# Moving the query/key preparation and splitting the value matmuls in a one-core adaptive-layernorm transformer block

## The chip, the cores and the metric

The kernel runs on one core of one Trainium2 chip. The metric is the device time of one execution in microseconds (us); lower is better. The chip's engines are named PE (TensorE, with PEld its weight loads), DVE (VectorE), ACT (ScalarE), POOL (GpSimd) and SP (SyncE, which here only issues DMAs).

## The reference

16 batches of 256 tokens with 128 features pass one block: a modulated layernorm, attention with 16 heads of width 8 (softmax over 256 keys, no scaling of the energies), a gated residual, a second modulated layernorm, and a linear layer whose operands are quantised in blocks of 32 to FP6 values. Cut to what matters:

```python
mod = (_silu(L0_c) @ L0_wmod).reshape(16, 6, 1, -1)
sa, ca, ga, sb, cb, gb = (mod[:, i] for i in range(6))   # ga, gb pushed to |.| >= 0.25
h = _layernorm(x) * (1 + ca) + sa
x = x + ga * attn(h, W_qkv, b_qkv, W_out, b_out)
h = _layernorm(x) * (1 + cb) + sb
x = x + gb * mx_linear(h, weight, bias)                  # FP6 (E2M3) blocks of 32

def attn(x, W_qkv, b_qkv, W_out, b_out):
    q, k, v = split(x @ W_qkv + b_qkv)                   # (16, 256, 16 heads, 8)
    energy = einsum('bqhe,bkhe->bqhk', q, k)
    a = softmax(energy, axis=-1) / sqrt(128)
    return einsum('bihv,bvhd->bihd', a, v).reshape(16, 256, 128) @ W_out + b_out
```

## The kernel before

Each engine runs its own program, written out by hand; semaphores order them. All engines walk the same list of **steps** b = -4 ... 17, one for each batch, and each step has 16 **slots** s = 0 ... 15, one for each head. Nothing but this written order decides what an engine does next, and an engine that waits for a semaphore holds up everything behind it in its program.

**Attention scores are computed twice.** `scores1` (L794) gives queries by keys; DVE takes the negated row maximum of it (`maxima`, L684). `scores2` (L809) gives keys by queries with that maximum already subtracted, because the maximum rides along as one more row of the operand `q_rows`; ACT takes the exponential of it (L551) into `probs`. `scores1` runs 20 slots ahead of `scores2` (`LEAD`), so slot s of step b holds head s of batch b in `scores2` and head s+4 of batch b+1 in `scores1`; from slot 12 on, `scores1` is in batch b+2. `scores1` has 3 banks of PSUM (the matmul result memory), `scores2` has 2: PE waits in slot s for the maximum of slot s-3 and for the exponential of slot s-2.

**The other PE work hangs in certain slots**, between one slot's score matmuls and the next one's. Here it is called filler: `values` (L824, probabilities times values, four times a step, for four heads each), `transpose_hd` and `linear` (L890, L896) of batch b-2, `transpose_o`, `transpose_norm` and `project_out` (L868, L876, L882) of batch b-1, `project_v` (L845) and two `transpose_max` (L858, which turn the row maxima into a row) of batch b+1.

**The operands of the scores are made for two batches (a pair p) at a time**, in step b = 2p-3 (`pre_pair`), so in the odd steps 1, 3, ... 11 for p = 2 ... 7; p = 0 and 1 are made ahead of the loop's steady part. PE transposes the normalised input (`transpose_x`, L835), ACT saves it (`save_hT`, L524), PE projects q and then k into the one bank `ps_pre` (`project_qk`, L851), and ACT evicts each twice, in full and rounded to the matmul's reduced format (`save_qk`, L531 and L532). POOL subtracts the two to get the low part (`low_part`, L319). SP stores high and low parts to memory (`store_parts`, L358 and L363, 1 MB for q, 1 MB for k) and they are read back with another layout into `q_rows` and `k_rows` (`lay_out`, L330, four DMAs of 512 KB): half of them are issued by SP, half by ACT. `scores1` of the pair's first head waits for all four, on the semaphore `laid_out`; that is **slot 12 of step 2p-2**, the even step behind the one that makes the pair.

```python
def before_scores1(b, s):
    wait(pe, (max_done, 16 * b + s + 1 - P1_BANKS))
    if s == 0 and b % 2 == 0:
        wait(pe, (laid_out[b // 2 % RING], 64 * (b // 2 // RING + 1)))
```

`q_rows` and `k_rows` hold three pairs (`RING`). The maxima of a batch are put into `q_rows` by SP in two halves (`place_max`, L370, two DMAs each); `scores2` waits for them in slot 0 and slot 8. SP also loads the modulation rows of a batch (`load_modb`, L378) and stores the result (`store`, L383).

Steps with a pair to prepare are called odd here, steps without one even (13 and 15 have none either and are counted with the even ones).

## Time and profile before

| | |
|---|---|
| Time, median of 3 runs | 343.15 us (341.19, 343.15, 343.37) |
| The profiled execution's own time | 341.19 us |
| Its span, first to last instruction | 339.3 us |
| PE busy / DVE / ACT / POOL | 82% / 72% / 61% / 51% of the span |
| Granted PE clock, mean over the span | 0.923 of full speed |
| DMA moved | 43.81 MB |

The span is 1.9 us shorter than the time of the same execution. "Busy" says how long an engine had an instruction at work; the share of the span is a mean over a start, sixteen steps and a tail, which have different limits. In the rows of busy time by stretch, below, the columns are: start and end of the stretch, its length, the busy time of PE, PEld, DVE, ACT and POOL (number of instructions in brackets), the granted PE clock as a share of 2.4 GHz, the share of DMA time and GB/s. A step is counted from its first `scores2` matmul to that of the next step. In a timeline a row gives start, duration, engine and line; the ends of PE's rows overlap the next start by up to 0.07 us, so distances are taken from start to start.

### The profile page before, as it was taken

The page shows a single profiled execution, that of the slowest core. Times are in us where ns is not written, and L with a number is a line of the kernel's source. Part 1 is how long each engine was busy: PE and PEld are TensorE (multiplying, and loading weights), DVE is VectorE, ACT ScalarE, POOL GpSimd, SP SyncE. Part 2 cuts the span into 40 slices and gives each one's busy share as a digit, 9 for nine tenths or more (in the row PEclk, how much of TensorE's full clock was granted, in tenths as well). Part 3 has the DMA queues.
Part 4 walks back from the last instruction along what each step waited for, and adds up shares of the span by engine and source line. Part 5 has one row for each costly group of instructions (what it writes and reads, how often), then busy time and mean ns, then how long its engine had stood idle before and what let it go on. Part 6 is the DMA issues. An engine that isn't in the chain of part 4 may idle for free.

```text
span 339.3 us, 7143 instructions
## 1 busy us (share of the span) xinstructions
PE 279.7 (82%) x2506; PEld 171.2 (50%) x2506; DVE 243.4 (72%) x581; ACT 207.5 (61%) x404; POOL 174.5 (51%) x330
## 2 busy tenths in 40 slices
PE   0831886989999999999998899899989999999742
PEld 0310764545555555555655565556555656555421
DVE  6577775667897679767976797679768878872243
ACT  6262014577668667777677667776777776677510
POOL 5910122316665656566665657575757364645620
PEclk9975555899999999999999999999999999999985
DMA  4679189016911692169316931495149510100000
GB/s 150 199 269 226 35 288 236 9 36 251 251 50 34 265 244 59 35 256 209 103 33 238 214 114 36 192 223 150 36 175 237 152 37 18 35 20 17 2 15 15
DMA packets 23970, 43.81 MB, mean 129 GB/s; under 512 B 2144, under 2 KB 7408, under 8 KB 23936
## 3 DMA queue, kind: packets, MB, share of 16 engines
q1 hardware_dynamic: 20128, 36.03, 35.0%
q10 hardware_dynamic: 3808, 7.34, 9.0%
q8 instruction: 20, 0.33, 0.4%
q14 instruction: 14, 0.11, 0.1%
HBM read 23.93 MB, written 18.91 MB: 126 GB/s over the span
## 4 chain that ended last, share of the span: by engine, by line
PE 55%; ACT 12%; issue 10%; DVE 9%; DMA 9%; POOL 4%; SPq 1%; ACTq 0%; DVEq 0%; POOLq 0%
PE ps_o L824 16%; PE ps_p L794 15%; PE ps_p L809 7%; ACT probs L551 5%; PE ps_pre L851 4%; DVE neg_max L684 3%; DMA parts_dram<-qk_parts 3%; PE ps_post L882 3%; PE ps_pre L845 3%; DMA k_rows<-parts_dram 3%; ACT qk_full_sb L531 2%; ACT qk_parts L532 2%; DMA q_rows<-maxT 2%; PE ps_post L890 2%; PE ps_pre L858 2%
## 5 line engine op out<-in xcount | busy, mean ns | idle before, releaser
L684 DVE TENSOR_REDUCE neg_max<-ps_p 128x2 f32<-128x512 f32 x256 | 165.4, 683 | 49.0 <-PE ps_p L794 48.0
L551 ACT ACTIVATE probs<-ps_p 128x512 f32<-128x512 f32 x256 | 146.2, 596 | 77.5 <-PE ps_p L809 73.8
L809 PE MATMUL ps_p<-q_rows,k_rows 64*128 64x256 f32 x512 | 117.1, 327 | 13.9 <-ACT probs L551 9.7
L794 PE MATMUL ps_p<-k_rows,q_rows 62*128 62x256 f32 x512 | 119.9, 339 | 8.1 <-DMA k_rows<-parts_dram 8.1
L794 PEld LDWEIGHTS ps_p<-k_rows,q_rows 62*128 62x128 f32 x512 | 79.4, 198 | 48.0 <-DVE neg_max L684 22.5
L809 PEld LDWEIGHTS ps_p<-q_rows,k_rows 64*128 64x128 f32 x512 | 74.3, 189 | 24.6 <-ACT probs L551 18.2
L824 PE MATMUL ps_o<-probs,v_aug 128*32 128x256 f32 x1024 | 69.4, 389 | 0.9 <-ACT probs L551 0.9
L429 POOL CAST max_parts<-neg_max 128x16 fp32r<-128x16 f32 x32 | 6.3, 196 | 74.3 <-DVE neg_max L684 74.3
L824 PEld LDWEIGHTS ps_o<-probs,v_aug 128*32 128x32 f32 x1024 | 26.9, 110 | 21.0 <-ACT probs L551 1.4
L448 POOL TENSOR_TENSOR rstd<-ve,minus_half 128x2 f32<-128x2 f32 x16 | 11.3, 704 | 35.1 <-DVE ve L609 35.1
L319 POOL TENSOR_TENSOR qk_parts<-qk_full_sb,qk_parts 128x512 fp32r<-128x512 f32 x14 | 17.7, 1266 | 17.0 <-ACT qk_parts L532 17.0
L851 PE MATMUL ps_pre<-hT,wqkv_sb 128*128 128x512 f32 x28 | 17.5, 709 | 9.2 <-ACT hT L524 5.8
L704 DVE TENSOR_TENSOR x<-ps_post,x_res 128x256 f32<-128x256 f32 x16 | 6.7, 420 | 15.5 <-PE ps_post L882 15.5
L537 ACT ACTIVATE v_aug<-ps_pre 128x256 f32<-128x256 f32 x16 | 6.1, 383 | 16.2 <-PE ps_pre L845 16.0
L543 ACT ACTIVATE maxT<-ps_pre 16x256 fp32r<-16x256 f32 x32 | 11.4, 357 | 6.0 <-DMA parts_dram<-qk_parts 5.4
L441 POOL TENSOR_SCALAR xhat<-x_all,nm,rstd 128x128 f32<-128x128 f32 x32 | 14.4, 461 | 0.8
L296 POOL TENSOR_SCALAR xh<-x,nm,rstd 128x128 f32<-128x128 f32 x30 | 13.1, 448 | 1.6
L438 POOL TENSOR_TENSOR rstd<-ve,minus_half 128x4 f32<-128x4 f32 x8 | 8.2, 1019 | 11.0 <-DVE ve L609 10.9
L311 POOL TENSOR_TENSOR hq<-h,rs 128x256 fp8e4<-128x256 f32 x15 | 9.2, 616 | 8.8 <-DVE rs L730 8.8
L882 PE MATMUL ps_post<-wout_b,onT 128*128 128x128 f32 x64 | 11.4, 301 | 2.6 <-ACT onT L555 2.6
L882 PEld LDWEIGHTS ps_post<-wout_b,onT 128*128 128x128 f32 x64 | 8.3, 190 | 9.4 <-ACT onT L555 5.7
L896 PE MATMUL ps_post<-wf_b,hdT 128*128 128x128 f32 x64 | 11.3, 301 | 2.0 <-ACT hdT L555 1.9
(104 smaller groups left out, 354.4 us busy)
## 6 DMA issues: line engine op xcount, KB each, us to landing
parts_dram<-qk_parts SPq DMA_DIRECT2D x8, 1024.0 KB, 4.4
parts_dram<-qk_parts SPq DMA_DIRECT2D x16, 512.0 KB, 3.8
q_rows<-parts_dram SPq DMA_DIRECT2D x9, 512.0 KB, 5.1
k_rows<-parts_dram SPq DMA_DIRECT2D x9, 512.0 KB, 9.1
modb<-mod_rows_dram SPq DMA_DIRECT2D x16, 256.0 KB, 3.3
q_rows<-parts_dram ACTq DMA_DIRECT2D x7, 512.0 KB, 7.0
k_rows<-parts_dram ACTq DMA_DIRECT2D x7, 512.0 KB, 10.5
out_dram<-out_sb SPq DMA_DIRECT2D x16, 128.0 KB, 1.7
```

The lines of the kernel that those rows point to most:

```text
L296: ins = eng.tensor_scalar(xh2[:, n, :], x1[:, n, :], nm2[:, n:n + 1], rstd2[:, n:n + 1], ALU.add, ALU.mult)
L319: eng.tensor_tensor(qk_parts[:, p % 2, kind, 1, :], qk_full_sb[:, kind, :], qk_parts[:, p % 2, kind, 0, :].bitcast(F32), ALU.subtract).the ...
L441: ins = pool.tensor_scalar(xhat[:, n, :], x_all[:, 2 * p + n // 2, n % 2, :], nm1[:, n:n + 1], rstd1[:, n:n + 1], ALU.add, ALU.mult)
L448: pool.tensor_tensor(rstd2[:, :], ve2[:, :], minus_half[:, 0:QT], ALU.pow).then_inc(rstd2_ready, 1)
L543: act.activation(maxT[:, half, :], ps_pre[0:16, 0:T], ACT.Copy).then_inc(maxT_saved, 1)
L551: act.activation(probs[:, v % 2, u % 4, :], ps_p2[:, u % 2, :], ACT.Exp).then_inc(exp_done, 1)
L684: dve.tensor_reduce(neg_max[:, half, :, r, j], ps_p1[:, (16 * b + s) % P1_BANKS, :].rearrange("p (q k) -> p q k", q=QT), AX_X, ALU.max, ne ...
L794: ins = pe.matmul(ps_p1[:, (16 * b + s) % P1_BANKS, t * T:(t + 1) * T], q_rows[64 * r:64 * r + ROWS1, slot, i, e, t * P:(t + 1) * P], k_ro ...
L809: ins = pe.matmul(ps_p2[:, u % 2, t * T:(t + 1) * T], k_rows[64 * r:64 * r + ROWS2, slot, i, e, t * P:(t + 1) * P], q_rows[64 * r:64 * r + ...
L824: ins = pe.matmul(ps_o[32 * j:32 * j + 32, half * T:(half + 1) * T], at[:, 2 * D * r:2 * D * r + 32], probs[:, v % 2, j, t * T:(t + 1) * T ...
L851: pe.matmul(bank[:, :], wqkv_sb[:, kind * E:(kind + 1) * E], hT[:, p % 2, :], start=True, stop=True).then_inc(full, 1)
L882: ins = pe.matmul(ps_post[:, t * P:(t + 1) * P], onT[:, t * P:(t + 1) * P], wout_b[:, b % 2, :], start=True, stop=True)
```

## The change

Five things are moved; no arithmetic changes. A "slot" is the `s` of the code.

- **PE**: `project_v` goes from slot 7 to 4, `project_qk` of q from slot 2 to 5, of k from slot 4 to 10. The first three `values` of a step are cut in two halves (one token tile each): from slots 6, 10, 13 to slots 6+7, 9+11, 13+15. The waits go with them: `transpose_max` now waits for the evicted q (first half) and k (second half).
- **ACT**: `save_hT` in slot 0 (was 1), the save of `hdT` in slot 1 (was 2), `save_v` in slot 4 (was 7), `save_qk` of q in slot 5 (was 3), of k in slot 10 (was 5). ACT issues no DMA any more.
- **POOL**: the low part of q comes behind `attn_weights`, that of k behind the second `split_max`; both were ahead of `attn_weights`.
- **SP**: `place_max` of the first half comes ahead of `store_parts` (was behind it). `lay_out` moves into the next step, ahead of everything else there, and SP issues all four DMAs.

```diff
@@ SP
             for b in range(-1, NB + 2):
-                p = low_pair(b)
+                early, late = low_pair(b), low_pair(b - 1)
                 if b == -1:
                     sp.wait_ge(rows_stored, 16)
                     load_modb(0)
+                if late is not None:
+                    lay_out(late, 0)
+                    lay_out(late, 1)
                 if has(b + 1) and b >= 0:
                     load_modb(b + 1)
                 if has(b - 2):
                     store(b - 2)
-                if p is not None:
-                    store_parts(p, 0)
-                    store_parts(p, 1)
                 if has(b + 1):
                     place_max(b + 1, 0)
-                if p is not None:
-                    lay_out(sp, p, 0, 0)
-                    lay_out(sp, p, 1, 0)
+                if early is not None:
+                    store_parts(early, 0)
+                    store_parts(early, 1)
                 if has(b + 1):
                     place_max(b + 1, 1)
@@ POOL
-                if low_pair(b) is not None:
-                    low_part(pool, low_pair(b), 0, q_saved)
-                    low_part(pool, low_pair(b), 1, k_saved)
                 if has(b):
                     attn_weights(b)
                 if norm_pair(b) is not None:
                     normalise1(norm_pair(b), 0)
+                if low_pair(b) is not None:
+                    low_part(pool, low_pair(b), 0, q_saved)
                 if has(b - 1):
                     invert_deviation(b - 1)
...
                 if norm_pair(b) is not None:
                     normalise1(norm_pair(b), 1)
+                if low_pair(b) is not None:
+                    low_part(pool, low_pair(b), 1, k_saved)
@@ ACT
-                    if s == 1 and pre is not None:
+                    if s == 0 and pre is not None:
                         save_hT(pre)
...
-                    if s == 2 and has(b - 2):
+                    if s == 1 and has(b - 2):
                         save(b - 2, hdT_full, f_full, hdT[:, :], ps_post[:, 0:T], hdT_saved)
-                    if s == 3 and pre is not None:
-                        save_qk(pre, 0, q_full, q_saved)
-                    if s == 5 and pre is not None:
-                        save_qk(pre, 1, k_full, k_saved, ps_post if pre < 2 else ps_pre)
+                    if s == 4 and has(b + 1):
+                        save_v(b + 1)
...
+                    if s == 5 and pre is not None:
+                        save_qk(pre, 0, q_full, q_saved)
-                    if s == 7 and has(b + 1):
-                        save_v(b + 1)
...
-                    if s in (11, 12) and low_pair(b) is not None:
-                        lay_out(act, low_pair(b), s - 11, 1)
+                    if s == 10 and pre is not None:
+                        save_qk(pre, 1, k_full, k_saved, ps_post if pre < 2 else ps_pre)
@@ PE
-                    if s == 2 and pre is not None:
-                        project_qk(pre, 0, q_full, ps_pre)
...
+                    if s == 4 and has(b + 1):
+                        project_v(b + 1)
+                    if s == 5 and pre is not None:
+                        project_qk(pre, 0, q_full, ps_pre, (v_saved, b + 2))
+                    if s == 6 and has(b):
+                        values(b, 0, [0])
...
+                    if s == 7 and has(b):
+                        values(b, 0, [1])
+                    if s == 8 and has(b + 1):
+                        transpose_max(b + 1, 0, (q_saved, 2 * (pre + 1) if pre is not None else 0), (v_saved, b + 2))
+                    if s == 10 and pre is not None:
...
-                            project_qk(pre, 1, k_full, ps_pre, (q_saved, 2 * (pre + 1)))
+                            project_qk(pre, 1, k_full, ps_pre, (maxT_saved, 2 * b + 3))
-                    if s == 10 and has(b):
-                        values(b, 1)
+                    if s in (9, 11) and has(b):
+                        values(b, 1, [(s - 9) // 2])
...
-                    if s == 13 and has(b):
-                        values(b, 2)
+                    if s in (13, 15) and has(b):
+                        values(b, 2, [(s - 13) // 2])
```

What stands in a row on the engines follows. First SP, in one odd step and the start of the even one behind it, before: `parts_dram` is the buffer in memory, `maxT` the row of maxima, `modb` the modulation rows.

```order
L378 DMA modb<-mod_rows_dram 128x512
L383 DMA out_0_dram<-out_sb 128x256
L358 DMA parts_dram<-qk_parts 256x1x1024
L363 DMA parts_dram<-qk_parts 128x2x512 x2
L370 DMA q_rows<-maxT 2x4x256 x2
L330 DMA q_rows<-parts_dram 32x8x512
L330 DMA k_rows<-parts_dram 32x8x512
L370 DMA q_rows<-maxT 2x4x256 x2
```

The same stretch of SP in the changed kernel; the even step begins with the row of L365.

```order
L379 DMA modb<-mod_rows_dram 128x512
L384 DMA out_0_dram<-out_sb 128x256
L371 DMA q_rows<-maxT 2x4x256 x2
L348 DMA parts_dram<-qk_parts 256x1x1024
L353 DMA parts_dram<-qk_parts 128x2x512 x2
L371 DMA q_rows<-maxT 2x4x256 x2
L365 DMA q_rows<-parts_dram 32x8x512 x2
L365 DMA k_rows<-parts_dram 32x8x512 x2
L379 DMA modb<-mod_rows_dram 128x512
```

The stores moved behind the first half of the maxima, the layout reads behind the second half, and the reads doubled on this queue because ACT's are here now.

Second, POOL in an odd step before, from the low parts (L319) to the weights of the linear layer (L453).

```order
L319 TENSOR_TENSOR qk_parts<-qk_full_sb,qk_parts 128x512 x2
L466 TENSOR_TENSOR wout_b<-wout_sc,modb 128x128
L468 TENSOR_TENSOR bias_b<-attn_bias,modb 128x128
L471 TENSOR_TENSOR x_res<-x_all,bias_b 128x256
L448 TENSOR_TENSOR rstd<-ve,minus_half 128x2
L296 TENSOR_SCALAR xh<-x,nm,rstd 128x128 x2
L300 TENSOR_TENSOR xm<-xh,modb 128x256
L304 TENSOR_TENSOR h<-xm,modb 128x256
L429 CAST max_parts<-neg_max 128x4x4
L431 TENSOR_TENSOR max_parts<-neg_max,max_parts 128x4x4
L453 TENSOR_TENSOR wf_b<-wfT,modb 128x128
```

POOL in the same stretch of the changed kernel, from behind `attn_weights` on.

```order
L471 TENSOR_TENSOR x_res<-x_all,bias_b 128x256
L319 TENSOR_TENSOR qk_parts<-qk_full_sb,qk_parts 128x512
L448 TENSOR_TENSOR rstd<-ve,minus_half 128x2
L296 TENSOR_SCALAR xh<-x,nm,rstd 128x128 x2
L300 TENSOR_TENSOR xm<-xh,modb 128x256
L304 TENSOR_TENSOR h<-xm,modb 128x256
L429 CAST max_parts<-neg_max 128x4x4
L431 TENSOR_TENSOR max_parts<-neg_max,max_parts 128x4x4
L319 TENSOR_TENSOR qk_parts<-qk_full_sb,qk_parts 128x512
L453 TENSOR_TENSOR wf_b<-wfT,modb 128x128
```

The low part of k now stands behind the whole second layernorm of batch b-1 and behind the second split of the maxima.

Third, PE in slots 4 to 6 of an odd step before (the score matmuls of a slot are the four rows of L794 and L809).

```order
L851 MATMUL ps_pre<-hT,wqkv_sb 128x512
L794 MATMUL ps_p<-k_rows,q_rows 128x256
L809 MATMUL ps_p<-q_rows,k_rows 128x256
L794 MATMUL ps_p<-k_rows,q_rows 128x256
L809 MATMUL ps_p<-q_rows,k_rows 128x256
L876 MATMUL ps_post<-ident,o_norm 128x128 x2
L794 MATMUL ps_p<-k_rows,q_rows 128x256
L809 MATMUL ps_p<-q_rows,k_rows 128x256
L794 MATMUL ps_p<-k_rows,q_rows 128x256
L809 MATMUL ps_p<-q_rows,k_rows 128x256
L824 MATMUL ps_o<-probs,v_aug 32x256 x8
L882 MATMUL ps_post<-wout_b,onT 128x128 x2
```

The same slots of the changed kernel, L844 being `project_v`, L850 `project_qk` of q and L823 half of a `values`.

```order
L844 MATMUL ps_pre<-wqkv_sb,hT 128x128 x2
L793 MATMUL ps_p<-k_rows,q_rows 128x256
L808 MATMUL ps_p<-q_rows,k_rows 128x256
L793 MATMUL ps_p<-k_rows,q_rows 128x256
L808 MATMUL ps_p<-q_rows,k_rows 128x256
L875 MATMUL ps_post<-ident,o_norm 128x128 x2
L850 MATMUL ps_pre<-hT,wqkv_sb 128x512
L793 MATMUL ps_p<-k_rows,q_rows 128x256
L808 MATMUL ps_p<-q_rows,k_rows 128x256
L793 MATMUL ps_p<-k_rows,q_rows 128x256
L808 MATMUL ps_p<-q_rows,k_rows 128x256
L823 MATMUL ps_o<-probs,v_aug 32x256 x4
```

The projection of k left slot 4 for slot 10, that of q came into slot 5, and only half of the `values` block stands in slot 6.

## Rows read from the trace of the kernel before

**Rows 1.** The page: busy time of each engine, granted clock, a group of DMA issues.

```profile
PE 279.7 (82%) x2506; PEld 171.2 (50%) x2506; DVE 243.4 (72%) x581; ACT 207.5 (61%) x404; POOL 174.5 (51%) x330
...
PEclk9975555899999999999999999999999999999985
...
parts_dram<-qk_parts SPq DMA_DIRECT2D x16, 512.0 KB, 3.8
```

**Rows 2.** Busy time by stretch: step 0, steps 1-12, 3, 4, 5, steps 13-15.

```profile
53.56:68.75 15.19, 14.24 (x120) 9.21 (x120) 11.00 (x26) 9.10 (x18) 5.13 (x12) 0.72 0.40 100
68.75:275.61 206.86, 191.55 (x1867) 116.80 (x1866) 161.19 (x396) 147.93 (x300) 124.47 (x238) 1.00 0.51 147
102.97:122.14 19.17, 17.66 (x163) 10.46 (x160) 13.62 (x32) 13.83 (x29) 11.57 (x22) 1.00 0.53 169
122.14:137.69 15.55, 14.55 (x154) 9.24 (x152) 13.57 (x39) 10.80 (x23) 9.94 (x20) 1.00 0.49 120
137.69:156.39 18.70, 17.36 (x164) 10.29 (x162) 13.20 (x31) 13.95 (x29) 11.58 (x22) 1.00 0.50 165
275.61:321.78 46.17, 41.51 (x408) 25.61 (x407) 28.50 (x72) 31.83 (x65) 24.40 (x49) 1.00 0.08 23
```

**Rows 3.** PE's timeline, slots 6 and 7 of step 2: start us, us.

```profile
93.73 1.07 PE L824 MATMUL ps_o<-probs,v_aug 128*32 128x256 f32 x16
94.73 0.71 PE L882 MATMUL ps_post<-wout_b,onT 128*128 128x128 f32 x4
95.37 0.38 PE L794 MATMUL ps_p<-k_rows,q_rows 62*128 62x256 f32 x1
...
95.81 0.71 PE L845 MATMUL ps_pre<-wqkv_sb,hT 128*128 128x128 f32 x4
```

**Rows 4.** PE's timeline, step 3; in brackets the idle time before, and what ended it.

```profile
109.75 1.10 PE L851 MATMUL ps_pre<-hT,wqkv_sb 128*128 128x512 f32 x2 [0.50 <-ACT qk_parts L532]
...
113.43 0.71 PE L882 MATMUL ps_post<-wout_b,onT 128*128 128x128 f32 x4 [0.35 <-ACT onT L555]
...
119.02 0.38 PE L809 MATMUL ps_p<-q_rows,k_rows 64*128 64x256 f32 x1 [0.36 <-ACT probs L551]
```

**Rows 5.** ACT's timeline, slots 10 to 12 of step 3.

```profile
120.60 0.36 ACTq L330 DMA_DIRECT2D k_rows<-parts_dram  x1
121.00 1.09 ACT L551 ACTIVATE probs<-ps_p 128x512 f32<-128x512 f32 x2 [1.55 <-PE ps_p L809]
```

**Rows 6.** POOL's timeline, step -1 (first row) and step 3.

```profile
47.89 0.22 POOL L431 TENSOR_TENSOR max_parts<-neg_max,max_parts 128x16 fp32r<-128x16 f32 x1
...
113.18 1.27 POOL L319 TENSOR_TENSOR qk_parts<-qk_full_sb,qk_parts 128x512 fp32r<-128x512 f32 x1 [2.23 <-ACT qk_parts L532]
...
120.40 0.22 POOL L431 TENSOR_TENSOR max_parts<-neg_max,max_parts 128x16 fp32r<-128x16 f32 x1
```

**Rows 7.** SP's timeline, step 3: the stores of k.

```profile
114.47 0.88 SPq L363 DMA_DIRECT2D parts_dram<-qk_parts  x2
```

**Rows 8.** DMA issues from 114 to 121 us (step 3): KB, us to landing.

```profile
k_rows<-parts_dram ACTq DMA_DIRECT2D x1, 512.0 KB, 8.6
```

**Rows 9.** DMA issues from 148 to 154 us (step 5): KB, us to landing.

```profile
k_rows<-parts_dram ACTq DMA_DIRECT2D x1, 512.0 KB, 11.9
```

**Rows 10.** The chain of waits through the start: start us, us, what.

```profile
19.82 5.69 DMA parts_dram<-qk_parts
...
25.92 9.06 DMA k_rows<-parts_dram
...
46.78 6.74 DMA q_rows<-maxT
```

**Rows 11.** PE's waits: us in total, times, longest.

```profile
PE ps_p L809 <- DMA q_rows<-maxT: 4.1, 1, 4.1
```

**Rows 12.** Busy time by stretch where the clock fell.

```profile
19.00:21.00 2.00, 0.00 (x0) 0.00 (x0) 1.97 (x7) 2.00 (x1) 0.00 (x0) 0.99 0.99 397
21.00:23.00 2.00, 0.00 (x0) 0.00 (x0) 1.77 (x5) 2.00 (x3) 0.00 (x0) 0.50 1.01 383
```

44 lines of the change are left out of this document (19 added, 25 removed).

## The prediction

> **What bounds the kernel now.** I read the page's busy times first [rows 1], then busy time step by step [rows 2], then the timelines of single steps. The page says that PE is busy 82% of the span and no other engine over 72%. That mean hides three parts: a start of 53.6 us up to the first `scores2`, sixteen steps to 321.8 us, and a tail of 17.5 us. In a step without a pair to prepare PE is busy 14.55 of 15.55 us, in one with a pair 17.36 of 18.70 [rows 2]. So the steps are PE-bound, with about 1.0 us (even) and 1.3 us (odd) in which PE stands still. Two odd steps, 3 and 7, are longer than 18.70; step 3 takes 19.17 us with 17.66 busy [rows 2]. DVE, at 13.57 of 15.55 us in an even step, is the next in line, with 1 us of room below PE's busy time.
>
> Where does PE stand still? Three places of step 3 show it [rows 4]: 0.50 us before the projection of k, because q must first be evicted from the same bank; 0.35 us before `project_out`, because ACT was evicting k; 0.36 us at slot 10, because two slots in a row (8 and 9) had next to no filler. The last is the pattern of the even steps too. A slot's score matmuls take PE 0.44 us, from 95.37 to 95.81 [rows 3], but ACT's exponential takes about 0.6 and DVE's maximum about as long, with two and three banks to run ahead. Filler lets them catch up; 1.00 us of `values` in one lump [rows 3] lets them run dry and the slots without filler then go at their pace. The extra in step 3 is ACT: its k layout DMA was issued only at 120.60, when the stores of k had landed, and the exponentials stood behind it, idle for 1.55 us [rows 5].
>
> **The steps alone.** If the stalls go, a step costs what PE is busy. Even: the halves of `values` (0.50 us each) stand in slots 6, 7, 9, 11, 13, 15, so a bare slot (10, 12) always has a filled one beside it: 0.44 + 0.94 = 1.38 us for two slots, against two exponentials of 0.6. The stall disappears but for a little DVE: I take 14.6 us for 15.6, with DVE at 13.6 to 14.0 close under it. Odd: the wait between the two projections goes (0.50), that of `project_out` goes (0.35), but k's two evictions (1.3 us) now stand in ACT's program right behind slot 10, where they hold the exponential of slot 11, and PE needs it for slot 13: PE spends 0.94 + 0.44 us on slots 11 and 12, the evictions and the exponential take 1.3 + 0.6. That is a new stall of about 0.5 us. Odd: 17.36 + 0.5 = 17.8 us. A pair of steps would take 32.4 us, where it averages 206.86 / 6 = 34.5 now [rows 2]. Splitting `values` adds no matmul, and ACT's early `save_hT` and `hdT` hide behind `values` in slot 1; edits costed at nothing, and 0.3 us a step if that cover were missing.
>
> **The layouts, which decide.** All four layout DMAs of a pair must have landed before slot 12 of the even step. I count from the start T of the odd step. Now: step 3 starts at 102.97; `project_out` ends at 114.14 [rows 4], T + 11.2; POOL's low part of k is long done (114.45), its stores are issued at 114.47, T + 11.5 [rows 6, 7]; the last layout is issued at 120.60 and lands 8.6 us later [rows 5, 8], at 129.2, T + 26.2. Slot 12 comes at about T + 31, so there are 5 us to spare.
>
> Changed: `project_out` comes earlier, because k's projection (1.05), its wait (0.50), the ACT wait (0.35) and half a `values` (0.50) are now behind it and `project_v` (0.64) is ahead: 11.2 - 2.4 + 0.64 = T + 9.4. POOL's second split ends 6.5 us after `project_out` (114.14 to 120.62) [rows 4, 6], since residual, statistics and second layernorm lie between; that gives T + 15.9. k is evicted by T + 15, so it is not what POOL waits for. The low part, 1.27 us [rows 6], then makes T + 17.2, where SP issues the stores, **5.7 us later than now**. The second half of the maxima follows, then at about T + 19 the q layouts, before the stores have landed. The stores land about 4.2 us after the first issue (0.4 between the two, 3.8 from issue to landing [rows 1]), T + 21.4; SP then issues the k layouts. At the start the same four layouts already all go through SP's queue: from the landing of k's store at 25.5 (19.82 + 5.69) to the last layout at 35.0 (25.92 + 9.06) it is 9.5 us [rows 10]. So they land at T + 30.9; the SP wait between them is covered, since the q layouts are still moving. I take T + 31.2, because the start had no score matmuls beside it.
>
> The bounds: stores as now but k layouts in 8.6 us [rows 8], T + 30.0; stores with 6.1 us (114.47 to 120.60 in step 3) or k layouts in 11.9 us as in step 5 [rows 9], T + 33.3.
>
> PE would be at slot 12 at 17.8 + 11.6 (12 of 16 slots of the even step, from the filler that stands in them) = T + 29.4. So it **waits some 1.8 us there, once a pair**, and the pair takes 31.2 + 3.0 (slots 12 to 15: four times 0.44 and 1.2 of filler) = 34.2 us, against 34.5 now. Six pairs: 206.9 - 205.3 = 1.6 us gained; by the bounds 11 gained if slot 12 is met in time (32.5 a pair), 11 lost at T + 33.3.
>
> **Start.** Now the maxima of batch 0 are issued behind pair 1's stores and land at 53.52 (46.78 + 6.74) [rows 10], while PE had stood waiting for them for 4.1 us, since 49.4 [rows 11]. With `place_max` ahead of the stores they land by 48, and `scores2` begins 4 us sooner. But the low part of k now waits for the second split, which ends at 48.1 [rows 6], so pair 1's k stores go at 49.4 instead of 43.8, and its layouts land at 49.4 + 4.2 + 9.5 = 63.1. Slot 12 of step 0 is at 65.2 now (53.56 plus 15.19 less its last four slots, 3.5). It can come 2.0 us sooner at most, and its last slots save another 0.5. I take 2.4 us; ends 0 and 4.5.
>
> **Steps 13 to 15** have no pair and no layout: 46.17 us now [rows 2]; 0.8 to 1.0 saved in each of the first two, 0.6 in the last, which has no `scores1`: 2.5 us. **The tail** is one chain of batch 15 through all engines with PE idle most of the time, and nothing of it is moved: 0.
>
> **Sum**, on the profiled execution (341.19 us, 1.9 above its span): 341.2 - 2.4 - 1.6 - 2.5 = 334.7 us. The other two runs of before lie 2.0 us above it, so the median is probably a little over what a fast execution gives: I predict 335.5.
>
> **Rivals.** (1) **The layouts come in time.** PE's wait is the difference of T + 31.2 and T + 29.4; should the stores or layouts be 1.8 us quicker, the pair takes 32.4: 341.2 - 2.4 - 12.5 - 2.5 = 324 us. For it: the layouts are alone on the DMA engines. Against it: no pair of the trace shows the k layouts under 8.6 us. (2) **The layouts come later, and the kernel is slower.** Same place, slot 12 of the even step; it decides from T + 32.2, since from there a pair takes 35.3 us and eats the 4.9 us of start and end. At T + 33.3 the sum is 341.2 - 4.9 + 11 = 347 us. For it: step 5's 11.9 us [rows 9]; and the queue has the stores, maxima, layouts and modulation rows of both engines now. The Trainium skill, page "DMA: Bandwidth & Descriptors", section "Issuing engines are not separate DMA queues", says that DMAs started by different engines run on the same 16 DMA engines, and that starting them from several only saves issue time; by that, moving ACT's half to SP costs 0.33 us an issue and no bandwidth, which speaks against this rival, and the start's four on one queue [rows 10] agree. (3) **The stalls inside the steps stay**, because DVE (13.6 to 14.0 of 15.6 us) becomes the bound where PE's lumps are gone. Then steps 13 to 15 give nothing and slots 12 to 15 keep their 3.5 us: 334.7 + 2.5 + 6 x 0.5 = 340 us. (4) **The clock falls in the new wait.** PE's granted clock was 0.99 from 19 to 21 us, with no matmul there, and 0.50 from 21 on [rows 12]; so a standstill of some 2 us behind light work was enough to go from 2.4 to 1.2 GHz, and it stayed there through the seventh of the page's 40 slices, to 59 us [rows 1]. At 1.2 GHz busy PE work of several microseconds takes twice as long; 3 to 4 us lost in each of six pairs make 334.7 + 21 = 356 us. Against it: PE is busy right up to the wait and at once behind it. The Trainium skill, page "TensorE: Matmul & The Clock Gate", section "HAM oscillation — how this bites in real kernels", describes just this, a wait for a DMA in each round that leaves the next round cold; the rows here show a fall only behind thin work.
>
> **Chances.** Forecast, 330 to 339.7: 0.46. In time: 0.12. Later: 0.20, most of it between 340 and 348. Stalls stay: 0.14. Clock: 0.08. The range for 8 in 10 leaves out the clock and the outer half of the first rival and the far end of the second: 325 to 346. A change of 1%, 3.4 us, is about the least that a measurement of this kernel can tell from none. Under 339.7: forecast and in time, 0.58. Between 339.7 and 346.6: stalls stay, and two thirds of the later case, 0.27. Above: 0.15.
>
> **What the changed profile should show.** Idle time of PE at L794 of 1 to 3 us, released by the DMA into `k_rows`, in slot 12 of each even step from 2 to 12; steps 13 and 14 at about 14.6 us; the first `scores2` near 49.5 us; no idle time of PE before the projection of k, and ACT's exponentials never idle behind a DMA issue; the stores of k issued some 17 us into an odd step. Wrong would be: the layouts' landing by more than 1 us either way, which moves the result by 6 us for each; a step that stays at 15.6 us; or a PE clock digit under 9 beyond 65 us.

## The result and the profile after

The changed kernel is **slower**: 371.13 us (median of 4 runs, 368.11 to 371.32) against 342.42 us of the kernel before (4 runs, 341.19 to 343.37). The ratio is 1.082, with a 95% interval of 1.075 to 1.089. The forecast of 335.5 us and its range up to 346 are missed, and the sign is wrong. The profiled execution took 370.78 us with a span of 368.9. Some executions of a kernel are several us slower than its others: the medians below are over all of them, the ratios leave the slow ones out.

The page of the changed kernel: busy time of the engines, the granted clock in 40 slices, the chain that ended last by engine and by its first lines, and three groups of DMA issues with their microseconds to landing. The first two lines answer to [rows 1].

```profile
PE 304.0 (82%) x2506; PEld 175.0 (47%) x2506; DVE 245.1 (66%) x581; ACT 211.6 (57%) x404; POOL 174.5 (47%) x330
...
PEclk9966556599989995799759995799779996999985
...
PE 37%; DMA 33%; POOL 12%; DVE 10%; issue 4%; SPq 2%; ACT 1%; POOLq 0%; DVEq 0%; ACTq 0%
...
parts_dram<-qk_parts SPq DMA_DIRECT2D x16, 512.0 KB, 3.7
q_rows<-parts_dram SPq DMA_DIRECT2D x16, 512.0 KB, 6.9
k_rows<-parts_dram SPq DMA_DIRECT2D x16, 512.0 KB, 9.3
```

PE does the same 2506 matmuls and is busy 24.3 us longer; and the clock row, which stood at 9 from the ninth slice up to the tail, now has dips of 5 to 7 at regular distances. DMA is a third of the chain that ended last.

PE's waits name the place (us in total, times, longest). The first line had 8.1 us in total in the kernel before, a single wait at the start.

```profile
PE ps_p L793 <- DMA k_rows<-parts_dram: 35.3, 8, 8.8
...
PE ps_p L808 <- ACT probs L552: 1.8, 6, 0.3
```

The second line was 9.7 us before, so the small stalls that the smoothing was aimed at are indeed gone. Seven of the eight waits on the layouts are new: one in slot 12 of step 0 (3.5 us) and one in slot 12 of each even step from 2 to 12 (3.3 to 4.6 us).

Busy time by stretch: step 0, steps 1 to 12, 3, 4, 5 and 14. These rows answer to [rows 2].

```profile
49.60:70.70 21.10, 17.57 (x121) 10.02 (x120) 12.51 (x28) 9.90 (x19) 5.23 (x13) 0.58 0.75 191
70.70:307.10 236.40, 211.60 (x1870) 119.92 (x1867) 162.95 (x397) 151.54 (x299) 124.85 (x239) 0.87 0.48 129
108.68:126.30 17.62, 17.33 (x165) 9.74 (x162) 12.56 (x28) 13.95 (x28) 10.26 (x19) 1.00 0.23 86
126.30:146.61 20.31, 16.34 (x157) 9.50 (x154) 14.82 (x42) 11.20 (x23) 11.28 (x23) 0.82 0.72 176
146.61:166.97 20.36, 20.07 (x166) 11.20 (x162) 12.64 (x28) 14.21 (x28) 10.25 (x19) 0.84 0.20 74
323.45:338.48 15.03, 14.35 (x149) 8.56 (x145) 11.20 (x26) 11.05 (x23) 8.47 (x18) 1.00 0.10 29
```

Steps 3 and 5 do the same work. At a granted clock of 1.00 it takes 17.62 us, at a mean of 0.84 it takes 20.36. (Step 3 has the full clock because the fall behind step 2's wait was over just before it began.) Steps 1 to 12 take 236.40 us for 206.86 [rows 2]; that is all of the loss. The `scores2` of batch 0 begin at 49.60 for 53.56, but step 0 then takes 21.10 us for 15.19 and is over 2 us later than before. Steps 13 to 15 (16.35, 15.03, 13.02) take 44.4 us for 46.17, the tail 17.4 for 17.5.

**Why the layouts are late.** SP's timeline, step 3 (T = 108.68) to the middle of step 4. These rows answer to [rows 7].

```profile
120.03 1.27 SPq L371 DMA_DIRECT2D q_rows<-maxT  x2
...
125.36 0.89 SPq L353 DMA_DIRECT2D parts_dram<-qk_parts  x2
126.29 2.07 SPq L371 DMA_DIRECT2D q_rows<-maxT  x2
128.49 0.83 SPq L365 DMA_DIRECT2D q_rows<-parts_dram  x2
129.52 1.06 SPq L365 DMA_DIRECT2D k_rows<-parts_dram  x2
```

The chain that ended last, the same stretch (start, us, what).

```profile
124.06 1.28 POOL qk_parts L319
...
125.78 3.73 DMA parts_dram<-qk_parts
...
130.27 11.26 DMA k_rows<-parts_dram
...
141.66 0.55 PE ps_p L793
```

POOL's low part of k begins at T + 15.4 and SP issues the stores of k as it ends, at T + 16.7; the q layouts go at T + 19.8, and the last k layout lands at 141.53, T + 32.85. PE's timeline in step 4 shows the other side.

```profile
137.05 0.64 PE L823 MATMUL ps_o<-probs,v_aug 128*32 128x256 f32 x8
...
141.66 0.55 PE L793 MATMUL ps_p<-k_rows,q_rows 62*128 62x256 f32 x1 [3.98 <-DMA k_rows<-parts_dram]
```

**What the wait does to the clock.** Stretches before, in and after that wait (the seventh number from the left, behind POOL's, is the granted clock). They answer to [rows 12].

```profile
137.00:138.00 1.00, 0.69 (x11) 0.16 (x8) 1.00 (x2) 0.99 (x2) 0.89 (x2) 1.00 1.05 227
138.00:140.00 2.00, 0.00 (x0) 0.00 (x0) 0.71 (x2) 0.00 (x0) 1.84 (x4) 0.83 1.05 206
140.00:141.00 1.00, 0.00 (x0) 0.00 (x0) 0.00 (x0) 0.00 (x0) 0.92 (x4) 0.50 0.91 277
...
152.00:153.00 1.00, 1.00 (x10) 0.78 (x9) 0.58 (x1) 0.63 (x3) 0.00 (x0) 0.51 0.00 0
153.00:154.00 1.00, 1.00 (x10) 0.88 (x11) 0.97 (x3) 0.54 (x2) 0.20 (x1) 1.00 0.00 0
```

In the wait the clock goes from 2.4 to 1.2 GHz (1.00, then 0.50), although PE had been fully at work up to it, and it is still at 1.2 GHz at 152, more than 10 us after the wait, with PE busy throughout. Slots 12 to 15 of step 4 and about the first four of step 5 are done at half clock. It is not the same in every pair: the clock fell in all six, for 3.4, 13.7, 13.6, 13.7, 10.2 and 6.8 us, with waits of 3.67, 3.98, 4.59, 4.10, 3.34 and 3.31 us.

### The profile page after: what moved, and what is told of

Same layout as the page of the kernel before. It is cut to its first block, busy times and chain, and to the rows that moved or that the text cites. A ratio compares the mean times of both kernels' runs of the same rounds, so it can differ in the third digit from the quotient of the medians.

```text
span 368.9 us, 7149 instructions
## 1 busy us (share of the span) xinstructions
PE 304.0 (82%) x2506; PEld 175.0 (47%) x2506; DVE 245.1 (66%) x581; ACT 211.6 (57%) x404; POOL 174.5 (47%) x330
## 4 chain that ended last, share of the span: by engine, by line
PE 37%; DMA 33%; POOL 12%; DVE 10%; issue 4%; SPq 2%; ACT 1%; POOLq 0%; DVEq 0%; ACTq 0%
DMA k_rows<-parts_dram 23%; PE ps_p L793 14%; DMA parts_dram<-qk_parts 10%; PE ps_o L823 9%; DVE neg_max L683 3%; POOL qk_parts L319 2%; POOL xh L296 2%; PE ps_pre L850 2%; POOL rstd L448 2%; PE ps_pre L834 2%; POOL xm L300 2%; POOL h L304 2%; PE ps_pre L844 2%; PE ps_post L881 2%; PE ps_o L867 1%
## 5 line engine op out<-in xcount | busy, mean ns | idle before, releaser
L793 PE MATMUL ps_p<-k_rows,q_rows 62*128 62x256 f32 x512 | 132.8, 364 | 35.3 <-DMA k_rows<-parts_dram 35.3
L793 PEld LDWEIGHTS ps_p<-k_rows,q_rows 62*128 62x128 f32 x512 | 87.2, 221 | 100.8 <-issue 48.2
L808 PE MATMUL ps_p<-q_rows,k_rows 64*128 64x256 f32 x512 | 130.1, 354 | 1.8 <-ACT probs L552 1.8
L823 PE MATMUL ps_o<-probs,v_aug 128*32 128x256 f32 x1024 | 90.5, 442 | 0.2 <-ACT probs L552 0.2
L808 PEld LDWEIGHTS ps_p<-q_rows,k_rows 64*128 64x128 f32 x512 | 84.0, 211 | 7.3 <-ACT probs L552 5.6
L823 PEld LDWEIGHTS ps_o<-probs,v_aug 128*32 128x32 f32 x1024 | 23.5, 116 | 22.0 <-issue 7.6
L448 POOL TENSOR_TENSOR rstd<-ve,minus_half 128x2 f32<-128x2 f32 x16 | 11.3, 704 | 37.7 <-DVE ve L608 37.7
L319 POOL TENSOR_TENSOR qk_parts<-qk_full_sb,qk_parts 128x512 fp32r<-128x512 f32 x14 | 17.9, 1275 | 11.5 <-ACT qk_parts L533 11.5
L850 PE MATMUL ps_pre<-hT,wqkv_sb 128*128 128x512 f32 x28 | 17.0, 694 | 5.2 <-ACT hT L525 5.2
L532 ACT ACTIVATE qk_full_sb<-ps_pre,bqkv_col 128x512 f32<-128x512 f32 x14 | 9.6, 689 | 8.9 <-PE ps_pre L850 8.9
L556 ACT ACTIVATE oT<-ps_o 128x512 f32<-128x512 f32 x16 | 9.6, 597 | 9.0 <-PE ps_o L823 8.8
L538 ACT ACTIVATE v_aug<-ps_pre 128x256 f32<-128x256 f32 x16 | 6.1, 383 | 14.8 <-PE ps_pre L844 14.6
L889 PE MATMUL ps_post<-ident,hd 128*128 128x128 f32 x32 | 8.0, 337 | 6.6 <-DVE hd L314 6.6
L525 ACT ACTIVATE hT<-ps_pre,shiftT,scaleT 128x256 f32<-128x256 f32 x16 | 8.2, 561 | 8.4 <-PE ps_pre L834 8.4
```

The lines of the kernel that those rows point to most:

```text
L319: eng.tensor_tensor(qk_parts[:, p % 2, kind, 1, :], qk_full_sb[:, kind, :], qk_parts[:, p % 2, kind, 0, :].bitcast(F32), ALU.subtract).the ...
L448: pool.tensor_tensor(rstd2[:, :], ve2[:, :], minus_half[:, 0:QT], ALU.pow).then_inc(rstd2_ready, 1)
L532: act.activation(qk_full_sb[:, kind, :], bank[:, :], ACT.Identity, bias=bias).then_inc(saved, 1)
L793: ins = pe.matmul(ps_p1[:, (16 * b + s) % P1_BANKS, t * T:(t + 1) * T], q_rows[64 * r:64 * r + ROWS1, slot, i, e, t * P:(t + 1) * P], k_ro ...
L808: ins = pe.matmul(ps_p2[:, u % 2, t * T:(t + 1) * T], k_rows[64 * r:64 * r + ROWS2, slot, i, e, t * P:(t + 1) * P], q_rows[64 * r:64 * r + ...
L823: ins = pe.matmul(ps_o[32 * j:32 * j + 32, half * T:(half + 1) * T], at[:, 2 * D * r:2 * D * r + 32], probs[:, v % 2, j, t * T:(t + 1) * T ...
```

## The experiments

The theory after the result: the loss has two parts, the wait for the layouts and the clock that falls in it, of like size. Its rivals: the new order inside the steps costs something by itself; the layouts are late because they all go through one queue; and, once the late layouts were settled, that not SP's order but the late low part of k makes them late. The sentence ahead of each diff names the kernel that it starts from.

**1. half_layout**, the changed kernel with layouts of half the size, so that they land before slot 12.

```diff
-sp.dma_start(dst.bitcast(F32), by_row[r]).then_inc(laid_out[p % RING], 16)
+sp.dma_start(dst[:, 0:HALF // 2, :].bitcast(F32), by_row[r][:, 0:HALF // 2, :]).then_inc(laid_out[p % RING], 16)
```

> The changed kernel, but each layout DMA reads only the first four of its eight head rows (256 KB instead of 512 KB, same row length), so the scores of half the heads use old operands; nothing else differs. Theory A (the layouts come after PE has reached slot 12; PE waits 4 us there and its clock falls to 1.2 GHz each time): half the data lands some 5 us sooner, the wait and every fall of the clock beyond the start go, odd steps take 17.6 us, even ones 15.0 us, the total is about 325 us. Rival B (the moved PE, ACT and POOL work is itself slower, the layouts only show it): pairs of steps stay above 36 us and the total above 350 us.

Measured: 328.14 us, ratio to before 0.956 (0.952 to 0.960). In step 3 (T = 93.53) the first layout was issued at T + 19.8 and the last landed 6.8 us later. No wait in slot 12 was left. Step 3, and what PE waits for in its place:

```profile
93.53:111.14 17.61, 17.31 (x165) 9.74 (x161) 12.69 (x28) 14.12 (x29) 11.06 (x21) 1.00 0.23 86
```

```profile
PE ps_pre L857 <- POOL max_parts L431: 7.7, 8, 1.1
```

So the new order of the steps is good by itself, and the 43 us between this run and the changed kernel (371.1 to 328.1) hang on when the layouts land. Some 3 of them are more than full layouts in time could give, as those of the first pair are halved too: `scores2` begins at 46.42 us here, for 49.60. The even steps 2, 8 and 10 take 15.7 us, not 15.05 as step 13: POOL is late with the second half of the maxima, and slot 14 waits 1.1 us for it. It is not the layouts' traffic: in step 12, where they land as in the others but POOL has no next pair to normalise, that wait is 0.7 us and the step takes 15.17. In steps 4 and 6 of its profiled execution, of 335.88 us, the clock fell behind that wait of 1.1 us, with no layout waited for, and stayed low for 3.4 and 6.8 us.

**2. warm_wait**, the changed kernel with PE kept at work while it waits: eight matmuls without use at 2.4 GHz take 3.7 us.

```diff
+if s == 12 and b % 2 == 0 and 2 <= b <= 12:
+    wait(pe, (x1_ready, b))
+    for _ in range(4):
+        pe.matmul(ps_post[:, :], ident[:, :], hT[:, 0, :], start=True, stop=True)
```

> The changed kernel with four extra projection-sized matmuls (about 4.2 us of PE work at full clock, into a bank whose content nobody reads) ahead of PE's wait for the layouts in slot 12 of the even steps 2 to 12. They add work only where PE would stand still. If the fall of the clock is a cost of its own beside the wait: the clock stays at 2.4 GHz from step 2 on, steps 3 to 13 take 17.6 (odd) and about 19.1 us (even), the total is about 352 to 356 us. If the wait alone makes the loss and the clock is only a symptom: no gain, 370 us or more.

Measured: 350.85 us, ratio 1.023 (1.018 to 1.028), a little under the 352 to 356 expected. Steps 4 and 5 by stretch:

```profile
126.62:144.71 18.09, 17.93 (x166) 10.03 (x162) 14.00 (x40) 10.84 (x23) 10.86 (x22) 1.00 0.80 198
144.71:162.32 17.61, 17.31 (x166) 9.74 (x162) 13.24 (x30) 14.19 (x29) 10.66 (x19) 1.00 0.25 87
```

The layouts are as late as in the changed kernel and the clock stays at 1.00: 20.3 us of the 371.1 were the clock's, in nothing but those six waits. (Each `pe.matmul` here shows as two in the trace.) The other 22.7 us, down to experiment 1, are the wait itself, the start and step 0.

**3. split_only**, the kernel before with its `values` blocks in halves and nothing else.

```diff
-if s == 6 and has(b):
-    values(b, 0)
+if s in (6, 7) and has(b):
+    values(b, 0, [s - 6])
...
-if s == 10 and has(b):
+if s in (9, 11) and has(b):
...
-if s == 13 and has(b):
+if s in (13, 15) and has(b):
```

> The kernel before with one part of the change alone: the three values blocks cut in halves in slots 6+7, 9+11, 13+15. If PE's small stalls between bare slots are what the halves remove: even steps 15.0 instead of 15.6 us, odd ones about 18.1, steps 3 and 7 still longer by their wait for the stores, total about 333 us. If the stalls are latencies that only move: 342 us, no difference.

Measured: 345.47 us, ratio 1.009 (1.006 to 1.012): slightly slower, against the expectation of a gain. Step 3, and two of PE's waits:

```profile
106.21:125.74 19.53, 17.63 (x166) 9.79 (x162) 13.33 (x30) 14.27 (x29) 11.17 (x21) 1.00 0.49 176
```

```profile
PE ps_pre L858 <- POOL max_parts L431: 7.7, 14, 0.7
...
PE ps_post L882 <- ACT onT L555: 5.1, 7, 0.8
```

With the halves alone slot 7 has `project_v` as well, slot 14 comes earlier and waits for POOL, and `project_out` waits longer for ACT: the odd step is 0.8 us longer than the usual 18.70 and the even one no shorter. The halves alone do not pay; with `project_v` in slot 4 they do (experiments 1 and 12). No run has `project_v` in slot 4 alone.

**4. proj_back**, the changed kernel with `project_qk` and `project_v`, their evictions and the low parts back where they stood before; SP's order and the halves as changed.

```diff
+if low_pair(b) is not None:
+    low_part(pool, low_pair(b), 0, q_saved)
+    low_part(pool, low_pair(b), 1, k_saved)
 if has(b):
     attn_weights(b)
...
+if s == 2 and pre is not None:
+    project_qk(pre, 0, q_full, ps_pre)
...
```

> The changed kernel with project_qk, project_v, save_qk, save_v and both low parts back at the places of the kernel before; halved values, save_hT, the save of hdT and SP's order (first maxima, stores, second maxima, all four layouts on SP) as changed. Theory A: the stores of k are issued at about T + 13 instead of T + 16.7, the last layout lands near T + 30.5 instead of T + 32.9, PE waits 0 to 2 us at slot 12 of the even steps and the clock holds: 334 to 343 us. If instead SP's single queue and order are what makes the layouts late, they still land at T + 32 or later and the total stays above 355 us.

Measured: 380.41 us, ratio 1.107 (1.101 to 1.114). The first expectation, that with an early k the layouts would be in time, fell; its alternative, above 355 us by SP's order, held. SP's timeline, step 3 (T = 109.95):

```profile
126.25 1.27 SPq L371 DMA_DIRECT2D q_rows<-maxT  x2
...
128.18 1.68 SPq L353 DMA_DIRECT2D parts_dram<-qk_parts  x2
```

The low part of k is early again, but its stores now stand in SP's program behind the first half of the maxima, which came at T + 16.3; so they go at T + 18.2, later still. The chain that ended last in the same run, from the stores of k in step 1 to the last layout in step 2:

```profile
87.78 7.84 DMA parts_dram<-qk_parts
...
95.98 8.89 DMA k_rows<-parts_dram
```

Here the q layouts had been issued at 92.03, 3.6 us before the stores landed, and the last layout landed 9.3 us after the stores; for the pair of step 3, with 1.6 us of such a head start, it was 11.3 us.

**5. sp_order_only**, the kernel before with SP's order alone changed (stores behind the first half of the maxima, all four layouts on SP in the next step).

```diff
+if late is not None:
+    for kind in range(2):
+        for r in range(2):
+            lay_out(sp, late, kind, r)
...
-if p is not None:
-    store_parts(p, 0)
-    store_parts(p, 1)
 if has(b + 1):
     place_max(b + 1, 0)
 if p is not None:
-    lay_out(sp, p, 0, 0)
-    lay_out(sp, p, 1, 0)
+    store_parts(p, 0)
+    store_parts(p, 1)
...
-if s in (11, 12) and low_pair(b) is not None:
-    lay_out(act, low_pair(b), s - 11, 1)
```

> The kernel before with SP's part of the change alone: place_max of the first half ahead of the stores, all four layouts on SP in the next step behind the second half of the maxima. PE, DVE, POOL and the rest of ACT as before. If SP's order alone makes the layouts late: the stores of k are issued at about T + 15.5 instead of T + 11.5, the layouts at T + 19, the last lands at T + 31 to T + 33 against slot 12 at T + 30.5; PE waits 1 to 2.5 us, and with the clock's fall the total is 350 to 370 us. If only the late projection of k does it: no wait, start 4 us shorter, 336 to 340 us.

Measured: 370.80 us, ratio 1.077 (1.069 to 1.086). PE's waits:

```profile
PE ps_p L793 <- DMA k_rows<-parts_dram: 31.1, 8, 9.0
```

SP's timeline, step 3 (T = 110.73):

```profile
124.34 1.29 SPq L370 DMA_DIRECT2D q_rows<-maxT  x2
...
126.29 1.66 SPq L363 DMA_DIRECT2D parts_dram<-qk_parts  x2
129.65 1.91 SPq L370 DMA_DIRECT2D q_rows<-maxT  x2
131.67 0.83 SPq L330 DMA_DIRECT2D q_rows<-parts_dram  x2
133.03 0.80 SPq L330 DMA_DIRECT2D k_rows<-parts_dram  x2
```

The last layout lands at 144.66, T + 33.9, which is 13.0 us after the first q layout was issued; the landing, and with it the time, is at the late end of what was expected. **SP's order alone is enough for a loss as large as the change's.** The late low part of k is not needed for it. In the changed kernel both hold the stores back: there it is the low part that SP waits for (T + 16.7), and with an early k it would be the first half of the maxima (experiment 4). The late k with SP's old order was not run, so what it costs alone is open.

**6. act_half**, the changed kernel with ACT issuing one layout of q and one of k, in slots 1 and 5 of the even step.

```diff
...
-lay_out(late, 0)
-lay_out(late, 1)
+lay_out_half(sp, late, 0, 0)
+lay_out_half(sp, late, 1, 0)
...
+if s in (1, 5) and low_pair(b - 1) is not None:
+    lay_out_half(act, low_pair(b - 1), s // 4, 1)
```

> The changed kernel with half of the four layout DMAs issued by ACT again, in slots 1 (q) and 5 (k) of the even step; everything else as changed. Theory A (the data moves when the stores have landed, and the queue does not matter): the last layout lands near T + 33 again, wait and clock as in the changed kernel, 366 to 374 us. Rival C (one queue is slower than two): the last layout lands by T + 31 or sooner, the wait is under 2.5 us, total under 360 us.

Measured: 374.13 us, ratio 1.087 (1.079 to 1.095), PE's wait on the layouts 36.8 us. The last layout landed 12.3 to 13.9 us after the first issue, for 12.4 to 13.7 us in the changed kernel: a second queue brings nothing, and the rival of the one queue is out, although ACT issued its k layout only 3.6 to 3.7 us after the first issue, where SP had needed 1.4 to 2.4. The Trainium skill, page "DMA: Bandwidth & Descriptors", section "Issuing engines are not separate DMA queues", says that DMAs started by different engines run on the same 16 DMA engines and that starting them from several saves only the time of issuing. These two runs, 371.1 and 374.1 us, agree.

**7. seven_eighths**, as experiment 1 with seven of eight head rows laid out, so that the wait becomes shorter but does not go.

```diff
-sp.dma_start(dst.bitcast(F32), by_row[r]).then_inc(laid_out[p % RING], 16)
+sp.dma_start(dst[:, 0:HALF - 1, :].bitcast(F32), by_row[r][:, 0:HALF - 1, :]).then_inc(laid_out[p % RING], 16)
```

> The changed kernel with each layout DMA reading seven of its eight head rows (448 KB), so that two heads use old operands. Half the data landed 6.2 us sooner, so an eighth less should land 1.5 us sooner: PE's wait in slot 12 falls from 4 to about 2.5 us. If the clock falls whenever PE stands still some 2 us behind full work, it still falls in most pairs and the total is about 360 us; if it falls only in longer waits, the total is about 342 us, the changed kernel's 371 less 9 us of wait and 20 us of low clock.

Measured: 351.25 us, ratio 1.022 (1.015 to 1.028), between the two expectations. Steps 4, 5 and 9:

```profile
123.28:139.50 16.22, 14.29 (x157) 8.60 (x153) 14.00 (x40) 10.84 (x23) 10.91 (x22) 1.00 0.80 204
139.50:157.12 17.62, 17.32 (x166) 9.75 (x162) 13.24 (x30) 14.21 (x29) 10.68 (x19) 1.00 0.25 86
...
211.40:231.67 20.27, 19.97 (x166) 11.10 (x162) 12.64 (x28) 14.23 (x28) 10.25 (x19) 0.85 0.20 75
```

The waits in slot 12 of the six even steps were now 1.93, 1.93, 2.61, 2.37, 2.03 and 2.66 us. In five of the pairs the clock fell, for 3.4 to 10 us. In step 2, with a wait of 1.93 us, it fell; in step 4, with one of the same length, it stayed at 1.00. So behind waits of about 2 us the clock may or may not fall, and a fall costs up to 2.7 us more in the odd step behind the wait.

**8 and 9. even_steps_only and even_two_queues**, the kernel before with the changed order of PE and ACT in the steps without a pair, since those need no late k. In 8 SP issues all four layouts; in 9 they stay on two queues, ACT's in slots 11 and 13.

```diff
+if s == 4 and has(b + 1) and pre is None:
+    project_v(b + 1)
...
-    values(b, 0)
+    values(b, 0, [0] if pre is None else range(QT))
...
```

> The kernel before with the changed PE and ACT order (project_v in slot 4, halved values, hdT saved in slot 1) in the steps without a pair alone, hdT's save in slot 1 in all, SP's order as before but all four layouts issued by SP. The odd steps keep their order, so the layouts land at T + 26 to 28, 3 us ahead of slot 12. Expected: even steps 15.0 instead of 15.6 us, steps 3 and 7 18.7 instead of 19.2 and 19.4, step 15 about 13.3 instead of 15.0, total 334 us. If the halves only shift the stalls, as in split_only: 341 us.

> As even_steps_only, but SP's part exactly as in the kernel before, and ACT again issues its half of the layouts, in slots 11 (q) and 13 (k). In even_steps_only PE waited 0.4 to 0.9 us in slot 7 of the even steps for the second half of the maxima, queued behind all four layouts; with half of them on the other queue that wait should go, as it is absent in the kernel before. Expected: even steps 15.1 us, odd 18.7, total 334 to 336 us. If the wait is the layouts' load and not their queue, even steps stay at 16.2 us and the total at 342.

Measured: 342.69 us, ratio 0.996 (0.993 to 1.000), and 342.44 us, ratio 0.996 (0.992 to 1.000). Neither is told from no change with confidence. Most even steps took 16.15 to 16.65 us, where they were to take 15. PE's waits in 8:

```profile
PE ps_pre L857 <- POOL max_parts L432: 5.8, 8, 1.1
...
PE ps_p L808 <- DMA q_rows<-maxT: 4.8, 6, 2.8
```

Steps 13 and 14, which have neither layouts beside them nor a pair to normalise, took 15.05 to 15.08 in both. So a smoother even step meets the maxima of the next batch too early: their split on POOL (slot 14), and in 8 also their placement, a DMA behind the layouts (slot 7). In 9 that second wait is all but gone (0.14 and 0.61 us, in two steps), as its expectation had it, and the steps stayed long even so; POOL's wait, 6.5 us in total, was still there. In 9 a wait of 1.14 us for POOL in step 4 was moreover followed by a fall of the clock for 6.8 us:

```profile
138.82:159.96 21.14, 19.82 (x166) 11.47 (x163) 12.10 (x26) 13.69 (x27) 10.55 (x19) 0.87 0.46 147
```

This is step 5, which takes 18.69 us at full clock. Behind a wait of 1.13 us in step 10 the clock did not fall.

**10. even_and_start**, as 9, with the first half of batch 0's maxima placed ahead of pair 1's stores.

```diff
+if b == -1:
+    place_max(0, 0)
...
-if has(b + 1):
+if has(b + 1) and b != -1:
     place_max(b + 1, 0)
```

> As even_two_queues, with the changed kernel's place_max ahead of the stores in the start alone (step -1). The first scores2 comes near 50 instead of 53.6 us, but pair 1's layouts move back with the stores; step 0 then ends 1 to 2 us earlier at best: 333 to 335 us. If pair 1's layouts come after slot 12 of step 0, PE stands still there and the clock stays at 1.2 GHz longer: 336 to 340 us.

Measured: 346.59 us, ratio 0.999 (0.994 to 1.005). The first `scores2` came at 49.25 us, and the 4 us were given back two slots later, since ACT's layout issue, at 51.30 and 55.15, stood waiting for the stores ahead of its exponentials. PE's timeline, step 0:

```profile
56.46 0.58 PE L811 MATMUL ps_p<-q_rows,k_rows 64*128 64x256 f32 x1 [5.64 <-ACT probs L553]
```

**11. lead_18**, the changed kernel with `scores1` running 18 slots ahead of `scores2`, not 20, so that it needs a pair's layouts in slot 14 and not in slot 12.

```diff
-LEAD = 20
+LEAD = 18
```

> The changed kernel with scores1 running 18 slots ahead instead of 20, so that the layouts are needed in slot 14 of the even step, about 1.4 us of PE work later. The layouts land when they did (T + 32.8); PE's wait falls from 4 to about 2.7 us, as in seven_eighths, and the clock falls in some pairs: 352 to 362 us. If the maxima then come too late for slot 14, the steps get longer and it is 370 us or more.

Measured: 375.76 us (367.56 to 382.02), with no interval for the ratio. The total wait on the layouts is 20.7 us for 35.3, yet the steps at full clock are longer too (steps 13 and 14 take 16.40 and 16.17 us), and the clock fell in five of the six pairs, with waits of 1.4 to 2.2 us. It gives nothing; why the odd steps take 22.4 us in it stays open.

**12. quiet_steps**, the kernel before with the changed order of PE and ACT in steps 0, 13, 14 and 15 alone, where no pair is prepared. ACT's second layout goes from slot 12 to 13, and `hdT` is evicted in slot 1.

```diff
+def alone(b):
+    return b == 0 or b >= 2 * NPAIR - 3
...
+if s == 4 and has(b + 1) and alone(b):
+    project_v(b + 1)
...
+if s in (9, 11) and has(b) and alone(b):
+    values(b, 1, [(s - 9) // 2])
...
+if s in (13, 15) and has(b) and alone(b):
+    values(b, 2, [(s - 13) // 2])
...
```

> The kernel before with the changed PE and ACT order (project_v in slot 4, halved values) in steps 0, 13, 14 and 15 alone, where no layouts are in flight, hdT saved in slot 1 everywhere, and ACT's issue of its half of the k layouts moved from slot 12 to 13. By the steps of the other runs: step 0 shorter by 0.6, steps 13 and 14 by 0.55 each, step 15 by 1.9, steps 3 and 7 by 0.5 and 0.7 because ACT finds the stores landed; together 4.8 us less than before, 338.5 us. If the clock or the remaining steps take it back, as in even_two_queues: 341 to 343 us.

Measured: **338.35 us against 344.05** of the kernel before on the same chip, ratio 0.982 (0.977 to 0.987). It beats both kernels. Steps 14 and 15:

```profile
291.79:306.85 15.06, 14.37 (x149) 8.56 (x145) 11.20 (x26) 11.05 (x23) 8.49 (x18) 1.00 0.08 30
306.85:319.86 13.01, 12.79 (x116) 7.61 (x112) 3.51 (x13) 9.73 (x20) 7.04 (x14) 1.00 0.04 13
```

They took 15.59 and 14.95 before, which is 2.5 us. Steps 3 and 7 gave 1.0 us together, about as expected; step 13 gave nothing, and start and step 0 are 1.5 us longer, where 0.6 less was expected. That makes the 2.0 us by which the span of the profiled execution is shorter. The rest of the difference of the medians, some 4 us, no step shows, and it is left open (the profiled execution of the kernel before, 341.19 us, is quicker than all eleven of this comparison): that the median is what was expected, 338.5, is in part luck.

## Why the prediction was wrong, step by step

**The steps alone: right for the odd, 0.4 to 1.1 us short for the even.** Odd steps at full clock take 17.62 us (predicted 17.8). Steps 14 and 15 take 15.03 and 13.02: together with 13 they were to give 2.5 us and gave 1.8, since step 13 still begins at half clock; with the clock up, in experiment 2, they gave 2.9. The 14.6 us of an even step was not reached: 15.03 in step 14, and 15.7 in experiment 1 in steps in which POOL also normalises the next pair, because POOL's second half of the maxima is late for slot 14. I had weighed DVE as what is late next, and it was POOL. That is 1.1 us in each of the pairs but the last, and rival 1 would have been some 330 instead of 324 us; experiment 1 measured 328.1, of which some 3 us are its shorter start.

**The layouts: the step that failed.** Its first parts held: `project_out` ended at T + 9.0 (predicted 9.4), the k stores went at T + 16.7 (17.2), the q layouts at T + 19.8 (19), and the stores landed at T + 20.8 (21.4). **The mis-sized term is the 9.5 us from the landing of k's stores to the last layout: it measured 12.0** (129.50 to 141.53; 10.9 to 12.1 in the six pairs). I had read it off the start [rows 10], where the q layouts had been issued 3.3 us before that landing, as SP's timeline of the kernel before shows:

```profile
19.39 1.68 SPq L363 DMA_DIRECT2D parts_dram<-qk_parts  x2
22.16 1.61 SPq L330 DMA_DIRECT2D q_rows<-parts_dram  x2
25.52 0.80 SPq L330 DMA_DIRECT2D k_rows<-parts_dram  x2
```

In step 3 of the changed kernel they were issued only 1.0 us before it, as SP reached them behind the stores and the second half of the maxima. Counted from the first issue of the four, both agree: 12.8 us at the start (22.16 to 34.98) and 13.0 here (128.49 to 141.53). What I called covered, the q layouts moving while SP waits for k, was a head start that the new place takes away. From my own T + 19 for the q layouts the same rows gave T + 31.8, and from the measured T + 19.8, T + 32.6; it measured T + 32.85. Over the six pairs the time from the first issue is 12.4 to 13.7 us.

Another reason could have made the term longer. In the changed kernel the modulation rows (256 KB) and the output (128 KB) are issued right behind the layouts, and at the start they are not. But experiment 4 has them there too, and its term still follows the head start: 9.3 us with 3.6 of it, 11.3 with 1.6. The trace of the kernel before says the same of its own pairs, of which I had taken only 8.6 and 11.9 us as bounds: in steps 3 and 7 the first q layout was issued 2.6 and 2.8 us before k's stores had landed, and the last layout landed 8.6 and 8.9 us after them; in steps 1, 5, 9 and 11 the head start was 0.6 to 0.9 us and the landing 10.6 to 12.2 us after. A term of 9.5 us belonged to a head start of 3.3 us, and my own times (T + 19 and T + 21.4) had 2.4.

**PE's side of it** was 0.4 us off: slot 12 was ready at 137.7, T + 29.0, against 29.4. Both errors add up to a wait of some 4 us instead of 1.8. With the clock up, a pair of steps then takes 35.7 us (steps 4 and 5 of experiment 2), not 34.2; steps 1 to 12 take 215.4 us there, where 205.3 were forecast. This is rival 2, which I had put from T + 32.2 on: the layouts landed later than that, and even with the clock up (experiment 2, 350.9 us) the kernel was slower than before. (Its counterpart, slot 12 met in time, has two prices in the prediction, 11 and 12.5 us; six pairs at 32.4 us give 12.5.)

**The clock: rival 4, given 0.08, and true.** I held against it that PE is busy up to the wait and at once behind it, and that the start showed a fall only behind thin work [rows 12]. The rows above show a fall in a standstill of 3.98 us between two fully busy stretches, and experiment 7 even with waits of about 2 us. Rivals 2 and 4 were taken for alternatives, when the first makes the second likelier: the clock fell in or behind all six waits of 3.3 to 4.6 us, behind five of six of 1.9 to 2.7 us (experiment 7), and behind one of two of 1.1 us (experiment 9). The price I had set, 3 to 4 us a pair, is close to the 21.0 us that steps 1 to 12 lose to it (236.4 less 215.4 of experiment 2), 3.5 a pair; what was off was the chance. The Trainium skill, page "TensorE: Matmul & The Clock Gate", section "HAM oscillation — how this bites in real kernels", describes a wait for a DMA in each round that leaves the next round at the low clock. The case here agrees, with 2.7 us more in the odd step behind the wait (20.36 for 17.62), even though more than 35 us of work lie between two waits.

**The start** was right in its first half: `scores2` at 49.60 (predicted 49.5). The layouts of pair 1 were to land at 63.1 and landed at 65.6. Here the term of 9.5 us held (9.6, with a head start of 2.9 us), and it was the stores of k that I had too short: issued at 49.7, as forecast, they took 6.3 us to land and not 4.2. PE waited 3.5 us for the layouts, and the clock, which had only come up at 60.8, fell again in that wait. Start and step 0 together are 1.95 us longer, where 2.4 us less were forecast.

**The account**, on the profiled execution: the forecast 334.7; step 0 and start 4.4 more (+1.95 for -2.4); steps 1 to 12 10.1 more by late layouts and shortfall of the even steps (215.4 for 205.3), 21.0 more by the clock; steps 13 to 15 0.7 more. That makes 370.9, and 370.78 was measured; it is a division of the measured time, not a test. Two of the three signs that were named as being wrong are there: the layouts 1.65 us later than forecast, and clock digits under 9 beyond 65 us.

## What to carry to other kernels

Time a group of queued transfers from the first issue of the group, at the rate that the group shows, and not from an event in its middle; and when a DMA is moved in one engine's program, look up when each of the transfers around it is now issued. On a PE-bound loop, price a new wait as its own length plus the clock that it may let fall, here about as much again (20.3 us for six waits of 23.0 us together), and do not take a short wait for safe: one of 1.1 us was enough once. Smooth those steps whose next need is far off: the same reordering that lost 8% with its transfers won 1.8% where the transfers all but stayed in place.
